# Norms, ranks and recurrent preparation in another order, in a fused attention, routed feed-forward and recurrent kernel

**Profiler page.** The page is one execution under the profiler, slowest core; times in us unless marked ns, Lnnn a source line. Parts: engine busy times, 40 slices in busy tenths (PEclk is TensorE's granted clock), DMA queues, the critical chain, the costliest instruction groups (busy, mean ns, idle before and its releaser), DMA issues. The chain is left out here.

```text
span 822.6 us, 13210 instructions
## 1 busy us (share of the span) xinstructions
PE 677.8 (82%) x4184; PEld 599.7 (73%) x4184; DVE 638.4 (78%) x1543; ACT 472.2 (57%) x868; POOL 359.3 (44%) x284
## 2 busy tenths in 40 slices
PE   3899888946875999987978999999872687699997
PEld 2777777934765999985866777877762476599997
DVE  5568777679866598779759999999978987568764
ACT  4444434207963455554767788887841697355553
POOL 4832332218822545433156056336431792354550
PEclk9999999987986999997999899999986697799999
DMA  8111000002220112121000000000000223012434
GB/s 342 62 51 59 0 0 0 1 0 103 103 91 26 65 66 89 59 71 38 1 0 2 1 1 0 0 0 1 0 1 0 97 83 117 26 64 91 141 107 149
DMA packets 27984, 43.38 MB, mean 53 GB/s; under 512 B 2256, under 2 KB 22736, under 8 KB 27296
## 3 DMA queue, kind: packets, MB, share of 16 engines
q1 hardware_dynamic: 24816, 34.64, 12.0%
q0 software_dynamic: 2976, 8.13, 2.8%
q10 hardware_dynamic: 144, 0.02, 0.0%
HBM read 26.23 MB, written 16.55 MB: 52 GB/s over the span
## 5 line engine op out<-in xcount | busy, mean ns | idle before, releaser
L1303 ACT ACTIVATE h_gh<-h_hid,g_vec 128x256 fp32r<-128x256 f32 x128 | 61.0, 476 | 98.0 <-PE h_hid L87 98.0
L1353 DVE TENSOR_TENSOR h_gl<-h_hid,h_gh 128x512 fp32r<-128x512 f32 x64 | 44.1, 689 | 48.3 <-ACT h_hid L1304 42.7
L1879 POOL TENSOR_TENSOR h_si<-h_si,h_xc 128x512 f32<-128x512 f32 x21 | 34.9, 1686 | 104.1 <-ACT h_si L1664 104.1
L958 DVE SCALAR_TENSOR_TENSOR k_ind<-l_exp,l_u,l_kth 8x512 f32<-8x512 f32 x100 | 73.9, 739 | 4.7 <-ACT l_exp L908 1.2
L87 PE MATMUL h_hid<-h_yg_h,g_w_h 128*128 128x256 f32 x256 | 76.4, 298 | 0.0
L87 PE MATMUL h_hid<-h_yg_h,g_w_l 128*128 128x256 f32 x256 | 74.8, 292 | 0.0
L87 PE MATMUL h_hid<-h_yg_l,g_w_h 128*128 128x256 f32 x256 | 74.7, 292 | 0.0
L87 PE MATMUL h_acc<-g_w_h,h_gh 128*128 128x256 f32 x256 | 73.2, 286 | 0.5 <-DVE h_gl L1353 0.5
L87 PE MATMUL h_acc<-g_w_h,h_gl 128*128 128x256 f32 x256 | 73.2, 286 | 0.0
L87 PE MATMUL h_acc<-g_w_l,h_gh 128*128 128x256 f32 x256 | 73.1, 285 | 0.0
L1748 DVE SCALAR_TENSOR_TENSOR h_xc<-k_light,g_vec,h_xc 128x512 f32<-128x512 f32 x72 | 65.3, 970 | 0.9 <-DVE h_z_l L1801 0.8
(11 more groups left out here) (336 smaller groups left out, 2312.0 us busy)
## 6 DMA issues: line engine op xcount, KB each, us to landing
tokens<-k_y SPq DMA_DIRECT2D x16, 512.0 KB, 2.8
k_keys<-tokens SPq DMA_DIRECT2D x13, 512.0 KB, 3.9
k_keys<-key_rows SPq DMA_DIRECT2D x14, 256.0 KB, 4.3
out<-g_x SPq DMA_DIRECT2D x7, 512.0 KB, 4.3
g_x<-in_x SPq DMA_DIRECT2D x2, 1536.0 KB, 11.8
raw_ff<-in_w SPq DMA_DIRECT2D x2, 1152.0 KB, 16.8
raw_ff<-in_gw SPq DMA_DIRECT2D x1, 1152.0 KB, 5.0
g_x<-in_x SPq DMA_DIRECT2D x2, 512.0 KB, 5.0
```

Of the source, the lines that this page charges most:

```text
L958: nc.vector.scalar_tensor_tensor(junk, exps, u, w.kth[:, 0:1].broadcast_to([B, N]), ALU.min, ALU.mult, accum_out=w.u[:, (j + 1) % 2:(j + 1 ...
L1303: nc.scalar.activation(w.gh[:, p, u % 2, :], whole, ACT.Gelu, bias=g.b1[:, u:u + 1])
L1353: nc.vector.tensor_tensor(w.gl[:, p, :, :], hid[p][:, :].rearrange("p (u s) -> p u s", u=2), w.gh[:, p, :, :].bitcast(F32), ALU.subtract). ...
L1879: nc.gpsimd.tensor_tensor(w.si[:, j, :], w.si[:, j, :], w.xc[:, par, j, :], ALU.mult).then_inc(s.h_m1, 1)
```

**Timings so far.**

| | before |
|---|---|
| measured time, median of 3 | 824.98 us (822.6 to 825.92) |
| profiled execution, its own time | 824.29 us |
| span of its trace | 822.6 us |
| TensorE (PE) busy | 677.8 us, 82% |
| VectorE (DVE) busy | 638.4 us, 78% |
| ScalarE (ACT) busy | 472.2 us, 57% |
| GpSimd (POOL) busy | 359.3 us, 44% |

**Task.**

```python
def _ffn_ref(x, ...):                       # routed feed-forward, used twice
    light_out = ffn(x, gamma_light, w1_light, b1_light, w2_light, b2_light)        # 256 -> 128 -> 256
    sel_scores, sel_idx = coor_descent_route(x, routing_token, NUM_HEAVY)          # 50 iterations, top 256 of 512 rows
    routed = x[batch_range, sel_idx]
    routed_out = ffn(routed, gamma_heavy, w1_heavy, b1_heavy, w2_heavy, b2_heavy)  # 256 -> 1024 -> 256
    routed_out = routed_out * sel_scores[..., None]
    heavy_out = jnp.zeros_like(x).at[batch_range, sel_idx].set(routed_out)
    return light_out + heavy_out

def _hawk(x, ...):                          # recurrent part, HID = 384
    gate, xh = jnp.split(jnp.einsum('ntc,hc->nth', x, input_w), 2, axis=-1)
    xh = conv(xh, conv_w, taps=4) + conv_b
    forget, inp = jnp.split(jnp.einsum('nth,gh->ntg', xh, gates_w) + gates_b, 2, axis=-1)
    alpha = jnp.exp(-8.0 * softplus(forget_base) * sigmoid(forget))
    xi = jnp.sqrt(1.0 - alpha ** 2) * sigmoid(inp) * xh
    h = scan(alpha, xi)                     # h[t] = alpha[t] * h[t-1] + xi[t]
    return jnp.einsum('nth,dh->ntd', gelu(gate) * h, output_w)

x = L0_attn_a_x                             # 8 x 512 x 256, float32
x = x + attention(_layernorm(x), ...)       # linear attention with relu, 32 heads of 8, then a projection
x = x + _ffn_ref(_layernorm(x), ...)
x = x + _hawk(_layernorm(x), ...)
x = x + _ffn_ref(_layernorm(x), ...)
```

**Modification.** In attention, ScalarE runs each tile of norm b+2 one place sooner, ahead of key/value tiles, and norm 1 is done between the key/value tiles of batch 0. At the end of the light phase the last `up` writes to the bank `out[0]` and no longer to `hid`, and batch 1 is ranked, spread and chosen there and no longer at the start of the heavy phase. In the heavy body `spread_ranks` stands behind `down(b, par, 0)`, and `chosen_rows` behind the third `lo_gelu`. For the recurrent phase, the variances, roots and scales are computed in the body of batch 6, for four batches and no longer five; norm 0, its turn and its split are in the body of batch 7; norm 1 is done by ScalarE at the end of the heavy phase and no longer by GpSimd in the recurrent one. Small buffers of that norm move to other tensors. The diff, without the hunk of those buffers and without two that follow from `out[0]` and the ranking in the light phase (ScalarE reads `out[0]`; VectorE gets the four `rank` calls, `coefficients` and `chosen_rows` of batch 1):

```diff
--- before.py
+++ after.py
@@ -400,13 +399,14 @@
                     queries(b + 1)
                     keys_values(b + 1, (0,))
                 split_pi(b)
-                for t in range(1, T):
-                    if more:
-                        keys_values(b + 1, (t,))
+                for t in range(T):
                     if far:
-                        norm(b + 2, (t - 1,))
+                        norm(b + 2, (t,))
+                    if more and 0 < t + 1 < T - 1:
+                        keys_values(b + 1, (t + 1,))
+                if more:
+                    keys_values(b + 1, (T - 1,))
                 if far:
-                    norm(b + 2, (T - 1,))
                     split_x(b + 2)
 
             act.dma_start(g.vec[:, :], a["vec"]).then_inc(ws.ld_vec, 16)
@@ -421,9 +421,10 @@
             norm(0)
             split_x(0)
             ln_root(nc, act, 1, g.ln_a, s.a_ln1, s.a_sd1)
-            norm(1)
             queries(0)
-            keys_values(0, range(T))
+            for t in range(T):
+                keys_values(0, (t,))
+                norm(1, (t,))
             act.wait_ge(ws.ld_pw, 16)
             nc.scalar.activation(att.pw_h[:, :, :], raw.pw[:, :, :], ACT.Copy).then_inc(ws.w_phi, 1)
             split_x(1)
@@ -814,9 +815,11 @@
             def up(b, j):
                 n = n0 + b
                 pe.wait_ge(s.f_ylo, KC * (n + 1))
-                if b > 0:
+                if b == B - 1:
+                    pe.wait_ge(s.f_lt, 2 * n - 2)
+                elif b > 0:
                     pe.wait_ge(s.f_gfull, n)
-                product(nc, hid[:, :], [(g.w1_h[:, k, ls], g.w1_l[:, k, ls], yt_h[j][:, k, :], yt_l[j][:, k, :])
+                product(nc, (out[0] if b == B - 1 else hid)[:, :], [(g.w1_h[:, k, ls], g.w1_l[:, k, ls], yt_h[j][:, k, :], yt_l[j][:, k, :])
                                            for k in range(KC)]).then_inc(s.f_h, 1)
 
             def down(b, j):
@@ -862,6 +865,7 @@
             spread_ranks(nc, pe, f, 0, rank_rows, s, g, kept)
             down(B - 2, 0)
             down(B - 1, 1)
+            spread_ranks(nc, pe, f, 1, rank_rows, s, g, kept)
 
         @block.sync
         def _(sp):
@@ -1007,6 +1012,11 @@
             coefficients(nc, v, f, 0, s, g, kept)
             v.wait_ge(r.r_const, CONSTS * (f + 1))
             chosen_rows(nc, v, f, 0, 0, rank_rows, s, g, kept)
+            v.wait_ge(r.r_next, 16 * (f + 1))
+            for t in range(T):
+                rank(nc, v, f, 1, t, kept.keys[:, 1, :], s, g, kept)
+            coefficients(nc, v, f, 1, s, g, kept)
+            chosen_rows(nc, v, f, 1, 1, rank_rows, s, g, kept)
 
         @block.gpsimd
         def _(pool):
@@ -1246,6 +1256,15 @@
                                      first=False, last=u == HU - 1)
                 mm.then_inc(s.b_dn, 1)
 
+            def turn_normed():
+                pe.wait_ge(s.b_ygl, n0 + B)
+                pe.wait_ge(s.b_num, IDX_STEPS * (n0 + B))
+                pe.wait_ge(sh.h_xn, T)
+                for k in range(KC):
+                    for t in range(T):
+                        mm = nc.tensor.transpose((yg, rank_rows)[k][:, t * P:(t + 1) * P], hawk_x.xn[:, t, k * P:(k + 1) * P], g.ident[:, :])
+                    mm.then_inc(sh.h_tp, 1)
+
             def body(b, par, prev2, prev, more, more2):
                 up(b, par, 0)
                 if prev:
@@ -1255,15 +1274,16 @@
                     down(b - 1, 1 - par, 3)
                 if more:
                     turn(b + 1, 1 - par)
+                if hawk_ln is not None and not more:
+                    turn_normed()
                 up(b, par, 2)
+                down(b, par, 0)
                 if more2:
                     spread_ranks(nc, pe, f, b + 2, rank_rows, s, g, kept)
-                down(b, par, 0)
                 up(b, par, 3)
                 down(b, par, 1)
 
             turn(0, 0)
-            spread_ranks(nc, pe, f, 1, rank_rows, s, g, kept)
             steps(body)(pe)
             down(B - 1, 1, 2)
             if hawk_ln is None:
@@ -1312,21 +1325,26 @@
             def body(b, par, prev2, prev, more, more2):
                 gelu(b, 0)
                 gelu(b, 1)
-                if hawk_ln is not None and not more:
-                    hawk_root(nc, act, 0, g, hawk_ln, sh.h_ln3, sh.h_sd3)
                 if prev:
                     output(b - 1, 1 - par)
                 if more:
                     hi_gathered(b + 1, 1 - par)
+                if hawk_ln is not None and more and not more2:
+                    hawk_root(nc, act, 0, g, hawk_ln, sh.h_ln3, sh.h_sd3)
+                if hawk_ln is not None and not more:
+                    for k in range(KC):
+                        act.wait_ge(sh.h_tp, k + 1)
+                        nc.scalar.activation(hawk_x.xt_h[:, k, :], (yg, rank_rows)[k][:, :], ACT.Copy).then_inc(sh.h_xhi, 1)
                 gelu(b, 2)
                 gelu(b, 3)
 
             hi_gathered(0, 0)
             steps(body)(act)
             if hawk_ln is not None:
-                for k in range(KC):
-                    act.wait_ge(sh.h_tp, k + 1)
-                    nc.scalar.activation(hawk_x.xt_h[:, k, :], (yg, rank_rows)[k][:, :], ACT.Copy).then_inc(sh.h_xhi, 1)
+                act.wait_ge(sh.h_tp, KC)
+                for t in range(T):
+                    nc.scalar.activation(hawk_x.xn[:, t, :], g.x[:, T + t, :], ACT.Identity, bias=hawk_ln.nb[:, T + t:T + t + 1],
+                                         scale=hawk_ln.rstd[:, T + t:T + t + 1]).then_inc(sh.h_xn, 1)
                 act.wait_ge(s.b_dn, PAIRS * (n0 + B))
                 act.wait_ge(s.b_join, B)
                 nc.scalar.activation(last_output(hawk_x)[:, :, :], acc[1][:, :].rearrange("p (k c) -> p k c", k=SLOTS), ACT.Copy).then_inc(s.b_o, 1)
@@ -1361,8 +1379,7 @@
                     row_moments(nc, v, b, g, s.b_mom)
 
             def body(b, par, prev2, prev, more, more2):
-                if hawk_ln is not None and not more:
-                    v.wait_ge(s.b_join, B)
+                if hawk_ln is not None and more and not more2:
                     hawk_variances(nc, v, 0, g, hawk_ln, sh.h_ln3)
                 lo_gelu(b, 0)
                 if more2:
@@ -1370,7 +1387,9 @@
                 lo_gelu(b, 1)
                 if not more:
                     if hawk_ln is not None:
-                        hawk_scales(nc, v, 0, g, hawk_ln, sh.h_ln3, sh.h_sd3)
+                        for k in range(KC):
+                            v.wait_ge(sh.h_xhi, k + 1)
+                            nc.vector.tensor_tensor(hawk_x.xt_l[:, k, :], (yg, rank_rows)[k][:, :], hawk_x.xt_h[:, k, :].bitcast(F32), ALU.subtract).then_inc(sh.h_xlo, 1)
                     else:
                         for k in range(SLOTS):
                             nc.vector.tensor_scalar(equal[:, k, :], rank_rows[:, :], kept.slots[:, k:k + 1], None, ALU.is_equal).then_inc(s.b_eq, 1)
@@ -1378,27 +1397,21 @@
                     coefficients(nc, v, f, b + 2, s, g, kept)
                 if more:
                     lo_gathered(b + 1, 1 - par)
+                lo_gelu(b, 2)
                 if more2:
                     chosen_rows(nc, v, f, b + 2, par, rank_rows, s, g, kept)
-                lo_gelu(b, 2)
+                if hawk_ln is not None and more and not more2:
+                    hawk_scales(nc, v, 0, g, hawk_ln, sh.h_ln3, sh.h_sd3)
                 if prev2:
                     combine(b - 2, par)
                 lo_gelu(b, 3)
                 if prev2 and more:
                     moments(b - 2)
 
-            v.wait_ge(r.r_next, 16 * (f + 1))
-            ranks(1, range(T))
-            coefficients(nc, v, f, 1, s, g, kept)
             lo_gathered(0, 0)
-            chosen_rows(nc, v, f, 1, 1, rank_rows, s, g, kept)
             v.wait_ge(r.r_all, 16 * (B - 2) * (f + 1))
             steps(body)(v)
-            if hawk_ln is not None:
-                for k in range(KC):
-                    v.wait_ge(sh.h_xhi, k + 1)
-                    nc.vector.tensor_tensor(hawk_x.xt_l[:, k, :], (yg, rank_rows)[k][:, :], hawk_x.xt_h[:, k, :].bitcast(F32), ALU.subtract).then_inc(sh.h_xlo, 1)
-            else:
+            if hawk_ln is None:
                 v.wait_ge(s.b_oh, 1)
                 nc.vector.tensor_tensor(o_l[:, :, :], acc[1][:, :].rearrange("p (k c) -> p k c", k=SLOTS), o_h[:, :, :].bitcast(F32), ALU.subtract).then_inc(s.b_ol, 1)
                 combine(B - 2, 0)
@@ -1418,6 +1431,9 @@
                 nc.gpsimd.tensor_tensor(xs, xs, kept.light[:, bass.ds(b * T, T), :], ALU.add).then_inc(s.b_join, 1)
 
             def body(b, par, prev2, prev, more, more2):
+                if hawk_ln is not None and not more:
+                    pool.wait_ge(sh.h_ln3, 1)
+                    hawk_norm(nc, pool, 0, g, hawk_x.xn, hawk_ln, sh)
                 if prev:
                     scatter_rows(nc, pool, n0 + b - 1, b - 1, o, token_rows, s, g)
                 if more2:
@@ -1428,10 +1444,6 @@
```

(27 more changed lines are left out.)

**Estimate beforehand.** TensorE was taken to bound the kernel in most places touched, with repeating waits to remove: 8.5 (attention loop) + 1.5 (its start) + 7 (heavy phases) + 4 (recurrent phase) = 21 us, so 824.98 - 21 = 804 us, range 797 to 814.

**Effect.** The edit saved 2.6% of the run time.

The changed kernel takes 802.51 us (median of 4 runs, 799.48 to 804.01), the kernel before took 823.79 us beside it (4 runs, 822.33 to 825.92). The ratio is 0.9735, with a 95% interval of 0.9696 to 0.9774. The span of the trace fell from 822.6 to 797.7 us, by 24.9 us, more than the medians: the traced execution of the changed kernel is the shortest of its four.

A forecast was written before the change was run, and what follows sets the result against it.

The forecast's parts named there:

- Attention, loop: Attention loop: norms ahead of ScalarE's last key/value tile shrink TensorE's six 1.7 us waits to a few tenths, 8.5 us.
- Attention, start: Start of attention: the 2.8 us wait for the first queries goes, part coming back at turn 1, gaining 1.5 us.
- Heavy phases: Heavy phases: most of 13.7 us of waits for ranks and gathered rows goes; net 7 us.
- 2 us for each light phase: Light phases: one more spread and choice on VectorE hold each end back by an estimated 2 us.
- The later spread of ranks in the heavy body: Heavy phases: spreading one product later, with ranking batch 1 early, removes most of 13.7 us of waits; net 7 us together.
- The rival to the forecast: Heavy turns: later gathers stall TensorE 1.6 us at twelve turns, 19 us; attention gain lost, 831 us; chance of slower 0.03.
- Recurrent phase: Recurrent phase: the turn's 1.9 us wait goes and norm 1 leaves GpSimd, which held VectorE up; 4 us together.

**Why the prediction was right, and where it was wrong.**

The forecast was 804 us, 21 us below the kernel before, by taking away waits of TensorE. The measured time is 802.51 us, a gain of 21.3 us, and the traces give 24.9 us. The direction and the size were right. The mechanism was right for three quarters: TensorE has 18.7 us less idle time, and the other 6.2 us are the same matmuls in less busy time, for which the forecast had no term. The terms of the sum missed one by one and partly cancelled, so that the total came this near is in part luck.

The largest gain is that of the heavy phases, 10.9 of 24.9 us, and its main cause is that the ranking of batch 1 left the start of the heavy phases, where TensorE and the gather of batch 1 waited for it. With it put back alone the kernel took 811.22 us, 11.4 us more of span; some 3.3 us of these lie in stretches that were as much longer in another run without this edit, so about 8 us are its own. The second piece is the norm of batch 1 (norm 1), which GpSimd did at the start of the recurrent phase. With it put back on GpSimd alone the kernel took 810.55 us and the recurrent phase 8.3 us more; the rest of its loss, 3.0 us of attention and 1.9 us of the first heavy phase, is not this edit's. With that norm on ScalarE, but in the recurrent phase, the kernel took 799.79 us.

- **Attention, loop: forecast 8.5 us from six waits of 1.7 us.** The waits did shrink to 0.27 us each, 7.0 us in five rounds. But five rounds of the loop became only 3.1 us shorter (93.6 against 96.7 us). TensorE's waits for VectorE's masked sums grew from 2.7 to 4.3 us, those for VectorE's low part of the rows from nothing to 1.0 us, and its matmuls were busy for 1.2 us more at the same granted clock, for a reason that no run shows. Behind the last turn attention took another 1.3 us more. The step that failed took a spared wait as spared time, without asking which engine is next. TensorE already waited 0.2 to 1.3 us for the masked sums in three of the rounds before.
- **Attention, start: forecast 1.5 us.** The turn of batch 1 came 3.4 us sooner (26.26 against 29.66 us) and that of batch 2 5.8 us sooner, of which 1.4 is the shorter wait at that turn and belongs to the loop. The forecast saw only the wait for the first queries, 2.8 us, of which 1.2 came back at the turn of batch 1. Behind that wait TensorE had run at half its clock: between the first two turns the granted clock was 0.91 and TensorE busy for 14.7 us, in the changed kernel 1.00 and 12.6 us. Another 0.9 us is a wait for VectorE's low part of batch 1, which is gone; ahead of it the split of the projection weights took 0.69 and not 1.23 us. With attention's start alone put back the same two turns came 4.3 and 6.6 us later, with a wait for the queries of 3.8 us. Part of this gain is luck in the order of two starts: in two other kernels that split began just behind a GpSimd instruction, and in the one whose attention was otherwise unchanged this cost 3.0 us. Together attention gave 7.5 us where 10 were forecast.
- **Heavy phases: forecast 7 us net.** They gave 10.9 us, and the light phases stayed the same. Ranking batch 1 early is worth 5.2 us in each of the two by turn 2, the turn of batch 2: with it put back that turn came 25.4 us behind the first, and in the changed kernel 20.2 us. The forecast took off 2 us for each light phase, for its longer end. The phases did not grow (65.9 and 65.7 us, against 65.9 and 65.8 before); without the ranking in it the second one took 64.3 us, so that the longer end cost 1.4 us there at most, and the other edits of the light phase had gained as much. In the first no cost shows. And the forecast left out the clock. In the first 27.4 us of the first heavy phase before, the granted clock was 0.72 and the matmuls up to turn 2 kept TensorE busy for 22.6 us; in the changed kernel they took 18.8 us at 0.83. So 7.2 us were gained there, 3.4 of them idle time, about 1.1 the spread of ranks that moved to the light phase, and 2.7 the clock.

  The granted clock in steps of 4 us from the first turn shows when it is lost. Behind the wait at the start of the phase (2.5 to 3.9 us) it is at the lower of the two levels in all of them, 1.2 GHz, here 0.50, and rises to the higher one, 2.4 GHz, in the third step. Where batch 1 is ranked in the heavy phase it falls again, behind a wait of 2.0 to 2.3 us for the rows of batch 1:

  | heavy phase | 0 to 4 us | 4 to 8 | 8 to 12 | 12 to 16 | 16 to 20 |
  |---|---|---|---|---|---|
  | first, kernel before | 0.50 | 0.50 | 0.91 | 0.52 | 0.63 |
  | first, changed | 0.65 | 0.50 | 0.99 | 1.00 | 1.00 |
  | first, batch 1 ranked there again | 0.70 | 0.50 | 0.93 | 0.60 | 1.00 |
  | second, kernel before | 0.65 | 0.50 | 0.93 | 0.65 | 1.00 |
  | second, changed | 0.64 | 0.50 | 1.00 | 1.00 | 1.00 |

- **The later spread of ranks in the heavy body**, which the forecast counted with the gains, brought nothing: with that body alone in the old order the kernel took 801.77 us. It gains 2.5 and 1.0 us in the first bodies and loses 1.3 and 2.1 us in the later ones, where the spread of ranks stands 1.2 us closer to the turn that needs the gathered rows. The rival to the forecast was this very loss, at 1.6 us for each of twelve turns; three turns waited, for 1.9 us in all. Its 831 us were also added up with only the loop's part of attention's gain lost: with all of the 10 us lost the sum is 833 us.
- **Recurrent phase: forecast 4 us.** It gave 6.4 us, 2.0 us less idle time and 4.4 us less busy time of TensorE for the same matmuls. The mechanism was the one forecast, and it was mis-sized, as it priced only the waits: with norm 1 on GpSimd the phase took 269.4 us, on ScalarE 261.1 us, and on ScalarE but one phase later 261.0 us. Four updates of x by VectorE that take 1.69 us alone took 5.68 us beside GpSimd's norm (5.72 us in the kernel before), and TensorE then waited 5.8 us and not 1.9. Its granted clock over the first 30 us of the phase was 0.89 and not 1.00, and of the 8.3 us between the two 5.9 are busy time at the lower clock. The clock of this phase varies by itself too: two kernels with the recurrent phase of the changed one were busy there for 3.2 and 3.8 us more. How much the norm of batch 0 and the scales, one batch sooner, gave on their own no run shows.

**What to carry to other kernels.**

A wait spared on the busiest engine is worth what the next engine leaves of it: look in the same rounds for the second wait before you multiply. At the start of a phase the same wait can be worth more than its length. In the start of attention, of the heavy phases and of the recurrent phase here, waits of TensorE of 2.0 to 5.8 us were followed by some us at half its clock, and where the wait went the matmuls behind it ran faster too; so the choices that let a phase begin with its inputs ready come first. And an elementwise instruction on GpSimd is priced by what VectorE does beside it, not by GpSimd's own idle time.

**What the runs showed of the hardware.**

- A VectorE instruction with two inputs in SBUF waited out a GpSimd instruction on SBUF that had begun just ahead of it: a split of 0.69 us took 3.12 us when it began 0.06 us behind a GpSimd instruction of 2.63 us, and ended 0.55 us behind its end; it took 0.69 us when it began 0.12 us ahead of one. In the latter case GpSimd's instruction took longer (3.07 us). The Trainium skill, GPSIMD Engine Reference, section 1 (Specifications), says that GpSimd shares its SBUF interfaces with VectorE, with contention for VectorE instructions in a 2-port mode or with two SBUF inputs. The trace agrees: the split has two SBUF inputs, and so have the four updates of x above. That the order of two starts less than 0.5 us apart decides about 3 us of a kernel I had not expected.
- TensorE's granted clock over the last 25 to 27 us of the first heavy phase, from the turn of batch 7 on, was 1.00 in the changed kernel, in that with the norm of batch 1 on ScalarE but later, and in those with attention's start or loop in the old order; it was 0.94 in the kernel before and in those with batch 1 ranked late, with the heavy body in the old order and with the norm on GpSimd. The stretch took 25.5 us in the first case and 27.0 to 27.1 in the second, though the kernels with batch 1 ranked late and with the old heavy body have the same instructions there as the changed one. In the changed kernel and its six variants TensorE waits there once for a split of VectorE (`h_gl`), and the clock falls behind that wait or doesn't. Its length does not decide: it stayed at 1.00 behind 2.23, 2.27 and 2.35 us and fell to half behind 2.24, 2.29 and 2.35 us. What sets this stays open.
- The starts of the heavy phases have a granted clock up to turn 2 of 0.72 in the first of the kernel before and 0.83 in both of the changed kernel. The Trainium skill, TensorE: Matmul & The Clock Gate, section "What's actually happening", has the throttled clock as the default state, which activity releases. The starts of the heavy phases agree in direction: TensorE stood idle for 4.8 us up to turn 2 at 0.72, and for 1.4 us at 0.83. Idle time alone does not give the size: the second heavy phase before had 5.0 us of it at 0.80, and the first one with batch 1 ranked late 4.8 us at 0.80.
